# Attention as one run of 64 query-tile steps, with the projections of the next head half spread over them

## The edit

The head loop becomes one loop over 64 steps (8 heads x 8 query tiles), with no break between heads. A head half is one sequence of one head: 5 projections (OWN) and one value product, six items. While the 4 steps of one half run, the items of the next half are done: one, two, two and one in the four steps. PSUM is laid out anew: one score buffer of two banks instead of two such buffers, two banks for turning, two for the items, one each for `pvb` and `wob`. The buffer `sc` has two parts instead of three. The three kinds of weights are loaded by three semaphores, and the splitting of the next head's weights is spread over the steps of ScalarE and GpSimd.

```diff
-        self.w_in, self.wo_in, self.table_in = ...
+        self.wqk_in, self.wv_in, self.wo_in, self.table_in = ...
...
-        sc = sb("sc", [P, 3, QG, 2 * P])
+        sc = sb("sc", [P, 2, QG, 2 * P])
...
-        duo = [ctx.enter_context(nc.psum_tensor(f"duo{i}", [P, QG, 2 * P], F32)) for i in range(3)]
+        score_bank = ctx.enter_context(nc.psum_tensor("score", [P, QG, 2 * P], F32))
+        turn_bank = [ctx.enter_context(nc.psum_tensor(f"turn{i}", [P, 512], F32)) for i in range(2)]
+        item_bank = [ctx.enter_context(nc.psum_tensor(f"item{i}", [P, 512], F32)) for i in range(2)]
...
+        def ahead_items(s):
+            place = (s + 1) % BT_
+            return (s + 1) // BT_ + 1, ((0,), (1, 2), (3, 4), (OWN,))[place]
+
+        def bank_of(u, n):
+            return item_bank[((OWN + 1) * u + n) % 2]
...
+            def project(u, h):
+                pe.wait_ge(w_low, OWN * j + h + 1)
+                if h == 1 and u:
+                    pe.wait_ge(v_moved, u)
+                elif h >= 2:
+                    pe.wait_ge(sind, 2 * (OWN * u + h - 1))
+                elif u:
+                    pe.wait_ge(sind, 2 * OWN * u)
...
+            def scores(s):
+                pe.wait_ge(roped, OWN * (s // BT_ + 1))
+                if s:
+                    pe.wait_ge(masked, s)
...
+            pe.wait_ge(wqk_in, 16)
+            for n in range(OWN + 1):
+                item(0, n)
+            for s in range(-1, STEPS + 2):
+                if s + 1 < STEPS:
+                    scores(s + 1)
+                u, items = ahead_items(s)
+                item(u, items[0])
+                if 0 <= s < STEPS:
+                    turn(s)
+                if 0 <= s - 1 < STEPS:
+                    weigh(s - 1)
+                if len(items) > 1:
+                    item(u, items[1])
+                if s >= 2:
+                    output(s - 2)
...
+            dve.wait_ge(table_in, 48)
+            for h in range(OWN):
+                rope(0, h)
+            for s in range(-1, STEPS + 3):
+                if 0 <= s - 3:
+                    add(s - 3)
+                if 0 <= s - 2 < STEPS:
+                    rest(s - 2)
+                if s + 1 < STEPS:
+                    largest(s + 1)
+                u, items = ahead_items(s)
+                if items[0] < OWN:
+                    rope(u, items[0])
+                if s + 1 < STEPS:
+                    normalise(s + 1)
+                if len(items) > 1:
+                    rope(u, items[1])
...
+            for h in range(OWN):
+                own_high(0, h)
+            move_values(0)
+            for s in range(-1, STEPS + 2):
+                j, t = s // NT, s % NT
+                if 0 <= s - 2:
+                    high(s - 2)
+                if t == 0 and s < STEPS:
+                    own_high(j + 1, 0)
+                if t == 1 and s < STEPS:
+                    own_high(j + 1, 1)
+                    own_high(j + 1, 2)
+                if t == 2 and s < STEPS:
+                    out_high(j)
+                    own_high(j + 1, 3)
+                    own_high(j + 1, 4)
+                if s + 1 < STEPS:
+                    exponential(s + 1)
+                if 0 <= s < STEPS:
+                    move(s)
+                if items[0] == OWN:
+                    move_values(u)
```

More of the change, by code:

```diff
@@ L1239, in __init__ @@
         self.wo = sb("wo", [P, QG, D])
-        self.w_in, self.wo_in, self.table_in = k.sem("qkv_in"), k.sem("wo_head_in"), k.sem("rope_in")
+        self.wqk_in, self.wv_in, self.wo_in, self.table_in = (
+            k.sem("wqk_in"), k.sem("wv_in"), k.sem("wo_head_in"), k.sem("rope_in"))
         self.dram = k.dram
     def load(self, sp):
-        sp.dma_start(self.wqkv[:, :, :, :], self.dram["w_qkv"][0]).then_inc(self.w_in, 16)
+        own = QG + 1
+        sp.dma_start(self.wqkv[:, 0:own, :, :], self.dram["w_qkv"][0, :, 0:own]).then_inc(self.wqk_in, 16)
         for table, name in ((self.cos, "cos"), (self.sin, "sin"), (self.window, "window")):
             sp.dma_start(table[:, :], self.dram[name]).then_inc(self.table_in, 16)
+        sp.dma_start(self.wqkv[:, own, :, :], self.dram["w_qkv"][0, :, own]).then_inc(self.wv_in, 16)
         sp.dma_start(self.wo[:, :, :], self.dram["w_o"][0]).then_inc(self.wo_in, 16)
@@ L1254, in attention_block @@
     cos, sin, window, wqkv, wo = ahead.cos, ahead.sin, ahead.window, ahead.wqkv, ahead.wo
-    table_in, w_in, wo_in = ahead.table_in, ahead.w_in, ahead.wo_in
+    table_in, wqk_in, wv_in, wo_in = ahead.table_in, ahead.wqk_in, ahead.wv_in, ahead.wo_in
     SCALE = float(HD) ** -0.5
-    R = (1 + QG) * B
+    OWN = 1 + QG
+    HALVES = KVH * B
+    STEPS = KVH * NT
     (proj, v_mm, v_moved, cosd, sind, roped, sc_mm, masked, maxed, nb_s, exp_s,
@@ L1265, in attention_block @@
         sb = lambda n, shape, dt=F32: ctx.enter_context(nc.sbuf_tensor(n, shape, dt))
-        wh = sb("wh", [P, QG + 1, KD, HD], F32R)
-        wl = sb("wl", [P, QG + 1, KD, HD], F32R)
+        wh = sb("wh", [P, OWN, KD, HD], F32R)
+        wl = sb("wl", [P, OWN, KD, HD], F32R)
         woh = sb("woh", [P, QG, D], F32R)
         wol = sb("wol", [P, QG, D], F32R)
-        qk = sb("qk", [P, 1 + QG, T])
+        qk = sb("qk", [P, OWN, T])
         v = sb("v", [P, NT, HD])
@@ L1285, in attention_block, with first_tile @@
         block = ctx.enter_context(nc.Block())
[L1287 to L1296, removed]
         def keys(t):
             return slice(P if t % BT_ == 0 else 0, 2 * P)
+        def first_tile(t):
+            return 1 if t % BT_ == 0 else 0
@@ L1302, in _ @@
+        def ahead_items(s):
[3 more added lines that the diff above has]
+            return item_bank[((OWN + 1) * u + n) % 2]
         @block.sync
         def _(sp):
[L1304 to L1308, removed]
+            for j in range(1, KVH):
+                sp.wait_ge(w_low, OWN * j)
+                sp.dma_start(wqkv[:, 0:OWN, :, :], dr["w_qkv"][j, :, 0:OWN]).then_inc(wqk_in, 16)
+                sp.wait_ge(wo_low, QG * j)
+                sp.dma_start(wo[:, :, :], dr["w_o"][j]).then_inc(wo_in, 16)
+                sp.wait_ge(v_mm, B * j)
+                sp.dma_start(wqkv[:, OWN, :, :], dr["w_qkv"][j, :, OWN]).then_inc(wv_in, 16)
@@ L1310, in _, with values @@
         @block.tensor
         def _(pe):
[L1312 to L1316, removed]
+            def values(u):
+                j, b = u // B, u % B
+                pe.wait_ge(wv_in, 16 * j + 16)
+                pe.wait_ge(sind, 2 * (OWN * u + OWN - 1))
+                for t in range(BT_):
+                    ts = slice((b * BT_ + t) * P, (b * BT_ + t + 1) * P)
                     for c in range(KD):
-                        last = pe.matmul(bank(4 + n)[:, t % BT_ * P:(t % BT_ + 1) * P], xT[:, c, t * P:(t + 1) * P],
-                                         wqkv[:, QG + 1, c, :], start=(c == 0), stop=(c == KD - 1))
+                        last = pe.matmul(bank_of(u, OWN)[:, t * P:(t + 1) * P], xT[:, c, ts],
+                                         wqkv[:, OWN, c, :], start=(c == 0), stop=(c == KD - 1))
@@ L1320, in values @@
                 last.then_inc(v_mm, 1)
[L1322 to L1328, removed]
+            def project(u, h):
+                j, bs = u // B, slice(u % B * S, (u % B + 1) * S)
+                pe.wait_ge(w_low, OWN * j + h + 1)
[5 more added lines that the diff above has]
+                    pe.wait_ge(sind, 2 * OWN * u)
@@ L1329, in project, with item @@
                 for c in range(KD):
-                    last = product(pe, dst, (wh[:, h, c, :], wl[:, h, c, :]), (xh[:, c, bs], xl[:, c, bs]),
+                    last = product(pe, bank_of(u, h)[:, :], (wh[:, h, c, :], wl[:, h, c, :]), (xh[:, c, bs], xl[:, c, bs]),
                                    c == 0, c == KD - 1)
                 last.then_inc(proj, 1)
-            def scores(j, t):
-                k0 = 1 if t % BT_ == 0 else 0
+            def item(u, n):
+                if u < HALVES:
+                    (values(u) if n == OWN else project(u, n))
@@ L1336, in scores @@
+            def scores(s):
+                t = s % NT
+                k0 = first_tile(t)
+                pe.wait_ge(roped, OWN * (s // BT_ + 1))
+                if s:
+                    pe.wait_ge(masked, s)
                 for h in range(QG):
-                    last = pe.matmul(duo[t % 2][:, h, keys(t)], qk[:, 1 + h, t * P:(t + 1) * P],
+                    last = pe.matmul(score_bank[:, h, keys(t)], qk[:, 1 + h, t * P:(t + 1) * P],
                                      qk[:, 0, (t - 1 + k0) * P:(t + 1) * P], start=True, stop=True)
@@ L1339, in scores @@
                 last.then_inc(sc_mm, 1)
[L1341 to L1399, removed]
@@ new lines, in turn, with weigh @@
+            def turn(s):
+                pe.wait_ge(norm_s, s + 1)
+                if s:
+                    pe.wait_ge(p_moved, s)
+                for kt in range(first_tile(s), 2):
+                    for h in range(QG):
```

(179 more changed lines are left out.)

## The computation

```python
q = (x @ wq).reshape(B, S, N_Q_HEADS, HEAD_DIM)
k = (x @ wk).reshape(B, S, N_KV_HEADS, HEAD_DIM)
v = (x @ wv).reshape(B, S, N_KV_HEADS, HEAD_DIM)
q, k = _rope(q, pos), _rope(k, pos)
scores = jnp.einsum('bqhgd,bshd->bhgqs', qg, k) * sm_scale
allowed = (j <= i) & (j > i - SLIDING_WINDOW)        # window of 128
attn = jax.nn.softmax(jnp.where(allowed, scores, neg), axis=-1)
out = jnp.einsum('bhgqs,bshd->bqhgd', attn, v).reshape(B, S, N_Q_HEADS * HEAD_DIM)
return out @ wo
```

## Where the time went without the edit

| what | value |
|---|---|
| time, median of 3 | 3043.67 us (3043.46 to 3044.6) |
| the profiled execution's own time | 3049.06 us |
| its span in the profile | 3047.3 us |
| TensorE matmul busy | 2664.6 us (87%) |
| VectorE busy | 2022.9 us (66%) |
| ScalarE busy | 1720.3 us (56%) |
| GpSimd busy | 816.9 us (27%) |
| mean granted TensorE clock | 0.956 |

### One profiled run, no edit

How to read it: one execution, slowest core, us unless ns; L and a number is a source line. 1 busy time by engine, 2 the same in 40 slices (tenths; PEclk the granted TensorE clock), 3 DMA queues, 4 the chain that set the end, 5 groups by cost and what they waited for, 6 DMA issues and landing times. The chain is left out here.

```text
span 3047.3 us, 37516 instructions
## 1 busy us (share of the span) xinstructions
PE 2664.6 (87%) x13380; PEld 2046.5 (67%) x13380; DVE 2022.9 (66%) x2971; ACT 1720.3 (56%) x3391; POOL 816.9 (27%) x546
## 2 busy tenths in 40 slices
PE   2699999899899999999999974899699999999993
PEld 1577777777787777777777753774377776777672
DVE  2187777777876876876777773331477776777676
ACT  3486676767766775866767656990233334333333
POOL 1244344344334433443443421000301111011102
PEclk7899999999999999999999986999899999999997
DMA  1443343334334323433433313430100000000001
GB/s 51 129 136 88 112 126 96 121 102 117 112 96 122 118 93 107 133 91 107 131 94 123 99 49 110 123 84 0 44 35 35 29 7 35 35 35 1 35 1 45
DMA packets 175735, 244.53 MB, mean 80 GB/s; under 512 B 54840, under 2 KB 122560, under 8 KB 165184
## 3 DMA queue, kind: packets, MB, share of 16 engines
q1 hardware_dynamic: 175552, 242.15, 26.0%
HBM read 236.86 MB, written 5.25 MB: 79 GB/s over the span
## 5 line engine op out<-in xcount | busy, mean ns | idle before, releaser
L866 POOL TENSOR_TENSOR in_wl<-ring,in_wh 128x512 fp32r<-128x512 f32 x288 | 404.8, 1408 | 819.5 <-ACT in_wh L752 819.2
L112 PE MATMUL mb<-xh,in_wh 128*128 128x512 f32 x1152 | 486.4, 422 | 94.4 <-POOL in_wl L866 94.4
L916 DVE SCALAR_TENSOR_TENSOR tmp<-mb,cw,tmp 128x511 f32<-128x511 f32 (+2 forms) x480 | 357.4, 747 | 191.2 <-ACT tmp L806 179.2
L114 PE MATMUL mb<-xh,in_wl 128*128 128x512 f32 x1152 | 466.8, 405 | 0.0
L113 PE MATMUL mb<-xl,in_wh 128*128 128x512 f32 x1152 | 464.6, 403 | 0.0
L112 PEld LDWEIGHTS mb<-xh,in_wh 128*128 128x128 f32 x1152 | 223.4, 194 | 161.8 <-ACT sgT L743 69.3
L1507 ACT ACTIVATE sc<-sc,nb 128x256 f32<-128x256 f32 (+1 forms) x256 | 120.2, 470 | 350.0 <-DVE nb L1432 350.0
L769 ACT ACTIVATE mix<-mix,msmall 128x128 f32<-128x128 f32 x1024 | 305.9, 388 | 20.3 <-DMA mix<-decay_rows 20.3
L114 PEld LDWEIGHTS mb<-xh,in_wl 128*128 128x128 f32 x1152 | 223.5, 194 | 55.2
L806 ACT ACTIVATE tmp<-mb,cw 128x512 f32<-128x512 f32 x160 | 124.7, 779 | 230.7 <-PE mb L114 230.7
L113 PEld LDWEIGHTS mb<-xl,in_wh 128*128 128x128 f32 x1152 | 224.9, 195 | 44.7
(11 more groups left out here) (206 smaller groups left out, 5900.3 us busy)
## 6 DMA issues: line engine op xcount, KB each, us to landing
ring<-in_w_in SPq DMA_DIRECT2D x288, 256.0 KB, 3.9
mix<-decay_rows SPq DMA_DIRECT2D x64, 1024.0 KB, 5.4
tmp<-exp_rows SPq DMA_DIRECT2D x96, 256.0 KB, 4.1
wraw<-in_w_out SPq DMA_DIRECT2D x64, 256.0 KB, 4.3
wqkv<-in_w_qkv SPq DMA_DIRECT2D x8, 1536.0 KB, 6.4
q<-in_codes SPq DMA_DIRECT2D x14, 768.0 KB, 6.5
am<-in_scales SPq DMA_DIRECT2D x28, 384.0 KB, 4.7
wo<-in_w_o SPq DMA_DIRECT2D x8, 1024.0 KB, 8.6
```

The source lines that it names most:

```text
L112: pe.matmul(out, lh, rh, start=start, stop=False)
L114: return pe.matmul(out, ll, rh, start=False, stop=stop)
L866: pool.tensor_tensor(wl[:, it % 2, :], ring[:, it % RING, :], plain(wh[:, it % 2, :]), ALU.subtract).then_inc(w_low, 1)
L916: ins = dve.scalar_tensor_tensor(out=tmp[:, n % TMP, a:], in0=step_bank[n % 4][:, 0:512 - a], scalar=cw[:, n, TAPS - 1 - a:TAPS - a], in1= ...
```

## Timing with the edit

The edit saved 2.2% of the run time.

The kernel took 2976.7 us (2975.99 to 2979.46, four runs) against 3044.14 us before, a ratio of 0.9779 with a 95% interval of 0.9762 to 0.9796.

A forecast was written before the change was run, and what follows sets the result against it. The prediction took TensorE to bound the attention stage: 719 us work, 2 us changes, 6 us first and last steps and 4 us waits make 731 us against about 785 us, removing 54 us; kernel 2990 us, range 2980 to 3008 us.

The forecast's parts named there:

- the waits go: Attention stage: 7.4 us of TensorE idle per head, about 60 us in eight heads, is filled by projections and value products.
- first and last steps and small waits: Attention stage after the change: some 6 us at first and last steps, where projections are missing, and 4 us of small waits.
- The three waits that the forecast named: TensorE waits before the change: 33.5 us for the attention output's low part, 6.9 us rotated keys, 6.2 us values.
- one score buffer and two items a step suffice: Attention steps: operands made one step earlier, so one score buffer should do; at most two items in some 12.8 us.
- I expect 719 us of TensorE work (8 x 89.8): Attention stage: TensorE's matrix work stays the same, taken from its busy time of 89.75 us in a head.
- 2 us for more changes between kinds of matmul: Attention stage: TensorE takes 2 us more because it changes more often between kinds of matmul.
- The way to slower: Attention heads: VectorE's in-order 70.7 us per head no longer overlapped, head about 103 us, kernel 3090 us; slower by over 0.2%: 0.03.

## Review

### Why the prediction was right in its mechanism and too high in its time

**Main cause, shown.** The attention stage is bound by TensorE, and before the change TensorE stood still at the end of every head and in steps that had no projection in them, since each step hangs on a chain through VectorE and ScalarE. The change gives TensorE other work for exactly those stretches. The stage went from 785.3 to 718.7 us, by 66.6 us, where the kernel's time fell by 67.4 us. Both parts are needed: with the break between heads put back alone the stage took 772.1 us (+53.4 us), with the projections of a half bunched in one step of four 749.8 us (+31.1 us), and with both 835.9 us (+117.2 us). That they cost more together is put down to their emptying the same pipeline: a break leaves the first steps of a head with little work, and bunching takes the filler out of them. This is argued, not shown.

**Right: the waits go.** The forecast took the idle of TensorE, some 7.4 us in a head, as removable, and allowed about 10 us for first and last steps and small waits. The profile shows 58.7 us of idle in the stage before and 11.4 us after: 8.9 us in the last half, which has nothing left to interleave, and 2.4 us in the first steps. The three waits that the forecast named, for the low part of the output, the rotated keys and the values, are 46.6 us of the 58.7 us. The lines that it left out went as well; they are these (total us, times, longest):

```profile
PE duo L112 <- issue: 5.8, 7, 0.8
PE pvb L1384 <- ACT pT L1523: 5.5, 8, 0.7
```

**Right: one score buffer and two items a step suffice.** In a middle head TensorE was busy for 87.80 of 87.80 us, and two neighbouring steps with two projections took 12.28 and 11.83 us, where the forecast had some 12.8 us. Such a step gives VectorE time for both rotations, although one rotation (2.83 us) lasts as long as one projection (2.81 us).

**Wrong: "I expect 719 us of TensorE work (8 x 89.8)".** This term is the miss. The forecast added 719 us of work, 2 us for more changes between kinds of matmul and 10 us of idle to 731 us for the stage. The stage took 718.7 us: 707.3 us busy and 11.4 us idle. The idle came out 1.4 us over the forecast and the work, with those 2 us, 13.7 us under it, so 12.3 of the 13.3 us by which the time was missed lie in the stage.

The forecast took the busy time of a head as its work. The stage's busy time fell from 726.6 to 707.3 us with the same 3424 matmuls, that of a head from 90.63 to 87.80 us. So 19.3 us came on top of 47.3 us of idle. The error would have been larger but for luck. The window that the forecast read for a head is 97.20 us with 89.75 us busy, while from one head's first projection to the next it is 98.10 us with 90.63 us busy (8 x 89.8 is 718.4, too, and not 719). Eight whole heads would have given 725 us of work, and a forecast of 2996 us.

What makes busy time larger than work is seen at the waits. The profile draws a matmul up to its modelled end, which in a stream lies behind the start of the next one (a product with the output weights is drawn 0.39 us long, and the next one starts 0.23 us after it). Ahead of a wait nothing follows, and that tail is shown as busy though TensorE could have taken new work. One group of turning matmuls in the kernel before shows it, ahead of a wait:

```profile
2470.00 1.04 PE L1397 MATMUL duo<-ident,sc 128*128 128x128 f32 x8
2472.09 0.50 PE L112 MATMUL wob<-woh,oh 128*128 128x512 f32 x1 [1.06 <-DVE ol L1463]
2472.42 0.39 PE L113 MATMUL wob<-wol,oh 128*128 128x512 f32 x1
```

The same group in the kernel after, in a stream:

```profile
2464.98 1.03 PE L1371 MATMUL turn<-ident,sc 128*128 128x128 f32 x8
2465.85 1.88 PE L1383 MATMUL pvb<-pT,v 128*128 128x512 f32 x4
```

From start to start it is 2.09 us against 0.87 us. The wait cost 1.22 us, and the profile calls 1.06 us of it idle; 0.16 us hide in the busy time. The first matmul behind the wait hides some more: the next one starts 0.33 us after it, and 0.23 us in a stream. So this wait puts 0.26 us into the busy time. The waits listed for the stage, without the one ahead of its first projection, fell from 81 to 12, so the 19.3 us are 0.28 us for each that went. Added up over every listed wait, tails and slower first matmuls are 20.8 us before the change and 2.8 us after it: 18.0 of the 19.3 us. The last 1.3 us are open; some gaps are too short to be listed. Other kernels with the same matmuls fit: with the break alone put back the waits rose to 59 and busy time by 11.0 us (0.23 us a wait), with the projections bunched alone the waits rose to 50 and busy time by 14.7 us (0.39 us a wait, but here the clock was also at half for 3.5 us).

The rival, that the new order of the kinds of matmul saves the work, doesn't hold. With only TensorE's old order within a step put back, the busy time of the stage rose by 2.0 us, and in 617 us in its middle TensorE stayed busy without a gap, with 87.7 us for a head as in the changed kernel. The 2 us that the forecast had for more changes between kinds of matmul are shown by no run either.

The Trainium skill, page "TensorE: Matmul & The Clock Gate", section "Step-by-step: what each phase is for", says that the drain of a matmul overlaps the filling by the next one, and its section "Single matmul latency" puts the constant part of a single bf16 matmul, issue and drain together, at about 166 ns at full clock. The 0.16 us of tail here, behind fp32 matmuls, are of that size. The page "Perfetto Trace Analysis", section "Tensor Engine Instruction (MATMUL, LD_WEIGHTS)", says that the profiler estimates a matmul's end and doesn't observe it, which fits how the idle time came out too small.

**The way to slower** was that VectorE's work is not overlapped, with 103 us for a head and 3090 us in all. It did not come in the changed kernel. With the break put back and the projections bunched something of the kind did: waits for the normalisation (47.7 us) and for the low part (31.7 us) make up most of 94.6 us of idle, and the kernel takes 1.0166 times the time before. Whether the rotations that stand ahead of the normalisation did it there, no run shows.

### What to carry to other kernels

Where one engine bounds a stage of short dependent steps, put the independent work of the next unit between the links of the chain, and let it run over the borders of the outer loop. Of the 66.6 us that both gave here, 35.5 us were left with the projections bunched, 13.2 us with the break between heads put back, and nothing with both. To forecast the gain take the work of the bound engine from start-to-start distances in a stretch without waits, not from its busy time: here the busy time of a head, 90.6 us, overstated its work by 2.8 us. And take the stretch from a point of one turn of the loop to the same point of the next. Expect the waits to stay where no next unit is left.

### What the runs showed of the hardware that was not expected

With the break put back and the projections bunched, TensorE's clock fell to 0.50 for some 3.4 us seven times in the eight heads. The windows of one such place (stretch, length, busy times, clock):

```profile
2546.00:2552.00 6.00, 3.68 (x18) 2.65 (x18) 3.75 (x9) 3.51 (x12) 2.68 (x2) 1.00 0.00 0
2552.00:2556.00 4.00, 3.11 (x10) 2.44 (x11) 3.88 (x7) 4.00 (x8) 2.52 (x3) 0.58 0.00 0
2552.70:2556.10 3.40, 3.21 (x10) 2.44 (x11) 3.25 (x5) 3.30 (x7) 2.62 (x3) 0.50 0.02 5
```

For these 3.4 us TensorE ran at 1.2 GHz, the lower of its two levels, and eight turning matmuls took 1.97 us there instead of the 1.10 us of the step before. In the 9 us before these slow matmuls TensorE had been idle for 2.90 and 2.40 us:

```profile
2546.80 1.10 PE L1378 MATMUL turn<-ident,sc 128*128 128x128 f32 x8 [2.90 <-DVE sc L1463]
...
2552.89 1.97 PE L1378 MATMUL turn<-ident,sc 128*128 128x128 f32 x8 [2.40 <-DVE sc L1463]
```

So here waits cost more than their own length. At half speed TensorE loses at most half of such a stretch, so the seven cost at most 12 us (an estimate from their lengths), a part of the 32.7 us by which the two losses together exceeded their sum. What decides that the clock falls, these runs don't show: with the break alone put back there is no such stretch between the first steps and the end of the stage, with the projections bunched alone there is one of 3.5 us in the last half, and with TensorE's old order there are two of 3.4 us, also in the last half. In the kernels before and after the clock is 1.00 through the stage but for its first microseconds.
